# A last addition split between ScalarE and GpSimd in an audio tower kernel

### Which function is being tuned?

```python
h = concat(x.reshape(64, 64, 4, 256).mean(2), fourier_features) @ tok_W.T + tok_b
z = layernorm(h)
q, k, v = split(z @ Wqkv)                       # 16 heads of 16
q, k = unit(rope(q)), unit(rope(k))
h = h + softmax(q @ k.T / 4) @ v @ Wo + bo       # within each sequence of 64 tokens
# FFT, sparse complex product and inverse FFT amount to one real 256x256 matrix (MIX)
h = h + real(ifft(einsum(fft(layernorm(h)), w))) + bias
```

### What does the change do?

The last operation of a tile is done in two. `mixed_scaled` on ScalarE, behind `keys_queries` in the same step, writes the product times the inverse standard deviation to a new SBUF buffer `mixed_sb`. `mixed_added` on GpSimd adds `h1_bf` to it one step later, and the store goes one step later too. What waited for `y` only because `ps_mix` or `g_rs` had to be free now waits for `mixed_ok`. On VectorE `mixed` is gone and `g_statistics` comes behind `normalised`. Each engine gets the first step of its loop by itself: TensorE loops over steps 7 to 30, ScalarE and VectorE over 10 to 29, GpSimd over 11 to 30, SyncE over 7 to 26.

```diff
--- before.py
+++ after.py
@@ -26,7 +26,7 @@
 QK_EPS = 1e-6
 RING = 4
 PAIR = 2
-MIN_AHEAD, MAX_AHEAD = -6, 3
+MIN_AHEAD, MAX_AHEAD = -7, 3
 
 
 def audio_tower(nc, x, w_tok, b_tok, w_qkv, w_o, b_o, w_re, w_im, b_ffn, dft, consts, pos_feat, out):
@@ -116,7 +116,7 @@
         g_bn, g_mv, g_ve, g_rs = (sb(name, [P, RING, width]) for name, width in
                                   (("g_bn", 6), ("g_mv", 2), ("g_ve", 1), ("g_rs", 1)))
         h1T_hi, h1T_lo = sb("h1T_hi", [P, PAIR, C, P], F32R), sb("h1T_lo", [P, PAIR, C, P], F32R)
-        y = sb("y", [P, RING, D])
+        mixed_sb, y = sb("mixed_sb", [P, RING, D]), sb("y", [P, RING, D])
 
         const_in, pos_in, tok_in, qk_in, v_in, o_in, freq_in, rows_in = (
             sem(name) for name in ("const_in", "pos_in", "tok_in", "qk_in", "v_in", "o_in", "freq_in", "rows_in"))
@@ -147,16 +147,17 @@
         attn_mm, h1_ok, h1_bf_ok = sem("attn_mm"), sem("h1_ok"), sem("h1_bf_ok")
         g_bn_ok, g_mv_ok, g_ve_ok, g_rs_ok = sem("g_bn_ok"), sem("g_mv_ok"), sem("g_ve_ok"), sem("g_rs_ok")
         h1T_mm, h1T_hi_ok, h1T_lo_ok = sem("h1T_mm"), sem("h1T_hi_ok"), sem("h1T_lo_ok")
-        y_mm, y_ok = sem("y_mm"), sem("y_ok")
+        y_mm, mixed_ok, y_ok = sem("y_mm"), sem("mixed_ok"), sem("y_ok")
 
         block = ctx.enter_context(nc.Block())
 
         START = -MAX_AHEAD
         END = tiles - MIN_AHEAD
-        FIRST = RING - MIN_AHEAD
-        LAST = FIRST + (tiles - MAX_AHEAD - FIRST) // RING * RING
-
-        def run(eng, order):
+
+        def run(eng, order, first, ahead=0):
+
+            last = first + (tiles - ahead - first) // RING * RING
+
 
             def step(j, s):
                 def at(ahead, job):
@@ -164,12 +165,12 @@
                         job(j + ahead, s + ahead)
                 order(at)
 
-            for j in range(START, FIRST):
+            for j in range(START, first):
                 step(j, j)
-            with eng.Fori(FIRST, LAST - RING + 1, RING) as j:
+            with eng.Fori(first, last - RING + 1, RING) as j:
                 for u in range(RING):
-                    step(j + u, FIRST + u)
-            for j in range(LAST, END):
+                    step(j + u, first + u)
+            for j in range(last, END):
                 step(j, j)
 
         def back(eng, done, n, m, tiles_back):
@@ -209,9 +210,9 @@
 
             def order(at):
                 at(3, load)
-                at(-6, store)
-
-            run(sp, order)
+                at(-7, store)
+
+            run(sp, order, -MIN_AHEAD, MAX_AHEAD)
             for n in range(RING):
                 sp.wait_ge(out_sent[n], 16 * len(range(n, tiles, RING)))
 
@@ -251,7 +252,7 @@
 
             def g_inverse_std(n, m):
                 pool.wait_ge(g_ve_ok, n + 1)
-                back(pool, y_ok, n, m, RING)
+                back(pool, mixed_ok, n, m, RING)
                 nc.gpsimd.tensor_tensor(g_rs[:, m % RING], g_ve[:, m % RING], minus_half[:], ALU.pow).then_inc(g_rs_ok, 1)
 
             def residual(n, m):
@@ -265,6 +266,13 @@
                 back(pool, y_ok, n, m, RING)
                 pool.wait_ge(h1_ok, n + 1)
                 nc.gpsimd.tensor_tensor(h1_bf[:, m % RING], h1[:, m % RING], bf_rows[:], ALU.add).then_inc(h1_bf_ok, 1)
+
+            def mixed_added(n, m):
+                pool.wait_ge(mixed_ok, n + 1)
+                pool.wait_ge(h1_bf_ok, n + 1)
+                if m >= RING:
+                    pool.wait_ge(out_sent[m % RING], 16 * nth_of_buffer(n - RING, m - RING))
+                nc.gpsimd.tensor_tensor(y[:, m % RING, :], mixed_sb[:, m % RING], h1_bf[:, m % RING], ALU.add).then_inc(y_ok, 1)
 
             def rope_cosine(n, m):
                 if m == 0:
@@ -278,6 +286,7 @@
 
             def order(at):
                 at(0, pair_frames)
+                at(-7, mixed_added)
                 at(-2, h_inverse_std)
                 at(0, pooled_frames)
                 at(-1, freq_sums)
@@ -286,7 +295,7 @@
                 at(-5, residual1)
                 at(-1, rope_cosine)
 
-            run(pool, order)
+            run(pool, order, RING - MIN_AHEAD)
 
         @block.scalar
         def _(act):
@@ -413,6 +422,12 @@
                                                 scale=head_mask[:, a:a + 1])
                 last.then_inc(qkT_ok, 1)
 
+            def mixed_scaled(n, m):
+                act.wait_ge(y_mm, n + 1)
+                act.wait_ge(g_rs_ok, n + 1)
+                back(act, y_ok, n, m, RING)
+                nc.scalar.activation(mixed_sb[:, m % RING], ps_mix, ACT.Copy, scale=g_rs[:, m % RING]).then_inc(mixed_ok, 1)
+
             def exps(n, m):
                 act.wait_ge(scores_mm, n + 1)
                 back(act, av_mm, n, m, RING)
@@ -428,6 +443,7 @@
                 at(-2, half_copied)
                 at(0, pT_high)
                 at(-2, keys_queries)
+                at(-6, mixed_scaled)
                 at(-2, values)
                 at(-3, mixing_high)
                 at(-5, h1T_high)
@@ -441,7 +457,7 @@
                 at(-3, o_weight_high)
                 at(-1, norm_ln)
 
-            run(act, order)
+            run(act, order, RING + 6)
 
         @block.vector
         def _(dve):
@@ -622,28 +638,18 @@
                 wait_apart(dve, g_mv_ok, n, pos_ok)
                 nc.vector.tensor_scalar_add(g_ve[:, m % RING], g_mv[:, m % RING, 1:2], LN_EPS).then_inc(g_ve_ok, 1)
 
-            def mixed(n, m):
-                dve.wait_ge(y_mm, n + 1)
-                dve.wait_ge(h1_bf_ok, n + 1)
-                dve.wait_ge(g_rs_ok, n + 1)
-                if m >= RING:
-                    dve.wait_ge(out_sent[m % RING], 16 * nth_of_buffer(n - RING, m - RING))
-                nc.vector.scalar_tensor_tensor(y[:, m % RING, :], ps_mix, g_rs[:, m % RING], h1_bf[:, m % RING, :],
-                                               ALU.mult, ALU.add).then_inc(y_ok, 1)
-
             def order(at):
                 at(-5, attn_added)
                 at(-2, norm_newton)
                 at(-3, den_inverse)
                 at(-3, attn_normalised)
                 at(-2, norm_inverse)
+                at(-2, normalised)
                 at(-5, g_statistics)
-                at(-2, normalised)
                 at(-4, attn_low)
                 at(-1, rope_sine)
                 at(0, qk_centred)
                 at(0, pT_low)
-                at(-6, mixed)
                 at(-2, half_sums)
                 at(-4, o_weight_low)
                 at(-3, mixing_low)
@@ -661,7 +667,7 @@
                 at(0, hT_low)
                 at(0, v_centred)
 
-            run(dve, order)
+            run(dve, order, RING + 6)
 
         @block.tensor
         def _(pe):
@@ -767,7 +773,7 @@
                     pe.wait_ge(half_ok, 2)
                 fore(pe, sin_ok, n, m, 1)
                 back(pe, e_ok, n, m, 1)
-                back(pe, y_ok, n, m, 4)
+                back(pe, mixed_ok, n, m, 4)
                 for c in range(C):
                     for q in range(S):
                         for r in range(R):
@@ -815,7 +821,7 @@
             def mix_product(n, m):
                 fore(pe, e_ok, n, m, 3)
                 fore(pe, o_n_ok, n, m, 3)
-                back(pe, y_ok, n, m, 1)
+                back(pe, mixed_ok, n, m, 1)
                 pe.wait_ge(h1T_lo_ok, n + 1)
                 dense(ps_mix, h1T_hi[:, m % PAIR], h1T_lo[:, m % PAIR], MIX, D).then_inc(y_mm, 1)
 
@@ -836,7 +842,7 @@
                 at(-2, mixing)
                 at(-2, attended)
 
-            run(pe, order)
+            run(pe, order, 7)
 
 
 def kernel(x, L0_tok_W, L0_tok_b, L0_attn_Wqkv, L0_attn_Wo, L0_attn_bo,
```

### Where does the old version spend its time?

One profiled execution on the slowest core, in us unless ns is written; L12 is line 12 of the kernel. 1 busy time (PEld: TensorE's weight loads), 2 busy tenths in 40 slices (PEclk: granted clock), 3 DMA queues, 4 the chain that ended last, 5 costly groups with the idle time before them and its releaser, 6 DMA issues.

```text
span 291.7 us, 12279 instructions
## 1 busy us (share of the span) xinstructions
PE 271.7 (93%) x4506; PEld 234.0 (80%) x4506; DVE 232.4 (80%) x715; ACT 186.0 (64%) x456; POOL 185.2 (63%) x235
## 2 busy tenths in 40 slices
PE   7759988999999999999999999999999999999773
PEld 7448866788888888888888888888888888887663
DVE  0445668889988888888888998888898888888664
ACT  2142666677767677777767766666777776677521
POOL 1554536777776676667777777667777777765422
PEclk9966999999999999999999999999999999999998
DMA  7942210202233222221222232222222200000001
GB/s 230 385 167 74 72 54 25 74 3 93 93 93 92 93 92 95 92 89 52 70 79 76 86 90 90 90 90 90 90 90 92 85 29 21 21 19 21 22 20 54
DMA packets 11553, 24.01 MB, mean 82 GB/s; under 512 B 1340, under 2 KB 7038, under 8 KB 11518
## 3 DMA queue, kind: packets, MB, share of 16 engines
q1 hardware_dynamic: 10032, 22.02, 23.1%
q10 hardware_dynamic: 1486, 1.51, 1.6%
HBM read 19.34 MB, written 4.19 MB: 81 GB/s over the span
## 4 chain that ended last, share of the span: by engine, by line
PE 77%; issue 2%; DVE 1%; ACT 1%; DVEq 0%
PE banks L672 46%; PE banks L678 11%; PE banks L787 11%; PE banks L775 6%; PE banks L798 2%; DVE h1T_lo L531 0%; ACT q_mask L412 0%; DVE qk_n L592 0%; DVE y L631 0%; DVE o_lo L522 0%; ACT h1T_hi L368 0%; ACT o_hi L362 0%; DVE g_mv L619 0%; DVE g_bn L615 0%; DVE g_ve L623 0%
## 5 line engine op out<-in xcount | busy, mean ns | idle before, releaser
L250 POOL TENSOR_TENSOR h_rs<-eps_t,minus_half 128x1 f32<-128x1 f32 x32 | 17.5, 548 | 73.4 <-DVE eps_t L550 73.4
L672 PE MATMUL banks<-w_hi,hT_hi 128*128 128x512 f32 (+1 forms) x128 | 48.8, 381 | 3.2 <-DVE hT_lo L516 2.0
L387 ACT ACTIVATE qk<-banks 128x512 f32<-128x512 f32 x32 | 19.2, 600 | 46.9 <-PE banks L672 46.9
L274 POOL TENSOR_TENSOR by_cos<-qk,const 128x512 f32<-128x512 f32 x32 | 41.2, 1286 | 6.9 <-ACT qk L387 6.9
L231 POOL TENSOR_TENSOR pair_sum<-x_in 128x512 f32<-128x512 f32 x32 | 41.6, 1300 | 6.0 <-DMA x_in<-x 5.9
L419 ACT ACTIVATE e<-banks 128x1024 f32<-128x1024 f32 x32 | 32.9, 1028 | 18.0 <-PE banks L775 18.0
L672 PE MATMUL banks<-w_hi,hT_lo 128*128 128x512 f32 (+1 forms) x128 | 43.4, 339 | 0.0
L672 PE MATMUL banks<-w_lo,hT_hi 128*128 128x512 f32 (+1 forms) x128 | 43.3, 338 | 0.0
L787 PEld LDWEIGHTS banks<-v_one,e 64*64 64x64 f32 x2048 | 33.0, 134 | 5.8 <-issue 5.7
L787 PE MATMUL banks<-v_one,e 64*64 64x17 f32 x2048 | 36.2, 208 | 0.3
L672 PEld LDWEIGHTS banks<-w_hi,hT_hi 128*128 128x128 f32 x128 | 24.2, 189 | 6.8 <-DVE w_lo L449 1.6
(11 more groups left out here) (89 smaller groups left out, 787.0 us busy)
## 6 DMA issues: line engine op xcount, KB each, us to landing
x_in<-x SPq DMA_DIRECT2D x32, 512.0 KB, 3.6
out<-y SPq DMA_DIRECT2D x32, 128.0 KB, 1.7
w_raw<-w_qkv SPq DMA_DIRECT2D x1, 512.0 KB, 5.2
dft_sb<-dft ACTq DMA_DIRECT2D x1, 384.0 KB, 3.5
w_raw<-w_tok ACTq DMA_DIRECT2D x1, 256.0 KB, 5.4
w_raw<-w_qkv SPq DMA_DIRECT2D x1, 256.0 KB, 6.7
w_freq<-w_re ACTq DMA_DIRECT2D x1, 256.0 KB, 8.8
w_raw<-w_o SPq DMA_DIRECT2D x1, 256.0 KB, 9.3
```

The source lines that it names most:

```text
L274: nc.gpsimd.tensor_tensor(by_cos[:, m % PAIR].rearrange("p (h d) -> p h d", d=HD), qk[:, m % PAIR].rearrange("p (h d) -> p h d", d=HD), ro ...
L672: mm = nc.tensor.matmul(ps, a[:, c, :], w[:, c, first:first + width], start=(c == 0 and k == 0), stop=(c == C - 1 and k == 2))
```

### What were the times without the change?

| what | value |
|---|---|
| median of three runs | 292.04 us (291.19 to 292.37) |
| profiled execution, its own time | 293.27 us |
| its span in the trace | 291.7 us |
| TensorE matmul busy | 271.7 us (93%) |
| TensorE weight load busy | 234.0 us (80%) |
| VectorE busy | 232.4 us (80%) |
| ScalarE busy | 186.0 us (64%) |
| GpSimd busy | 185.2 us (63%) |
| mean granted TensorE clock | 0.979 of full speed |

### What happened to the run time?

Run time went up by 2.1%.

The changed kernel takes 297.86 us (297.38 to 298.45), the one before 291.9 us over its four executions beside it: 1.0207 times as long, with a 95% interval of 1.0175 to 1.0239. That is slower, as forecast, but more than twice the forecast loss, and above the stated range. The profiled execution took 297.40 us, with a span of 295.5 us.

The account below looks back on a forecast made before the run. TensorE was taken to bound the middle. Terms 0.7 (middle), 0.7 (drain), 0.8 (end) and 0.6 (returns) summed to 2.8 us, 294.8 from 292.0; since the middle may show nothing, it predicted 294.4 us, between 291.9 and 296.8.

Parts of the forecast that it names:

- VectorE's relief buys nothing, and GpSimd's addition is free: Middle: VectorE loses a 0.47 us operation a step without gain, as TensorE bounds; GpSimd's added 0.74 us falls into idle time.
- The scaling delays the scores by 0.05 us in most steps, 0.7 us over the middle, at most 2: Some 24 middle steps: scores wait for ScalarE's scaling, starting 0.05 us later at most steps; 0 to 2 us, likeliest 0.7.
- Two steps of the drain, 0.7 us: Drain: the scaling, issued about 0.36 us behind q_mask, delays the scores in two steps, 0.7 us.
- The very end, 0.8 us: Last tile: the 0.48 us operation becomes a scaling of about 0.46, handoff of 0.09 and GpSimd addition of 0.74; 0.8 more.
- Longer loops, 0.6 us for two returns more: Loop returns: TensorE's loop goes round six times instead of four, adding 0.6 us; shifted loops may cost some tenths more.
- The way to a faster kernel: Loop returns: relieving VectorE's full queue removes all 0.3 us stalls and some small waits, giving 290.2 us; faster chance 0.11.

### Why the forecast had the sign right and the size wrong

The main cause of the loss: TensorE's attention scores overwrite the PSUM bank in which the mixing product lies, so in every step they wait for whoever reads that product. VectorE had ended its reading 0.58 us ahead of them. Now ScalarE reads it behind its copies of the queries, too late by 0.1 us for the scores of the middle; in the drain the scores start 0.42 us later behind those copies than they did. Three kernels show it. The split alone, without the moved statistics and the longer loops, took 298.1 us against 291.2. With the scaling cut from 256 columns to 16, which ends it 0.2 us earlier, the kernel fell from 297.7 to 294.4 us and the step from 7.90 to 7.79. With the full scaling one place later in ScalarE's list, the same work on every engine, it rose to 306.95 us and the step to 8.26. The changed kernel also moved h1's statistics behind the normalising of the queries and keys on VectorE. That delays TensorE's embedding, just ahead of the scores, by as much, so in 18 of the 25 middle steps it is the embedding that comes late and in six the scaling that the scores wait for. With the statistics put back all 25 wait for the scaling, and the kernel takes 297.7 us all the same.

Point by point:

- *VectorE's relief buys nothing, and GpSimd's addition is free.* Right for the middle. With the scaling cut to 16 columns VectorE is busy for 219.8 us instead of 232.4 and GpSimd makes its whole addition, and the step is 7.79 to 7.80 us, against 7.79 in the kernel before. Of GpSimd's 23.5 us of additions 16.3 came out of its wait for `eps_t` (73.4 to 57.1 us).
- *The scaling delays the scores by 0.05 us in most steps, 0.7 us over the middle, at most 2.* This step failed. The mechanism was right and its term too small, in two ways. The handoff was taken as 0.1 us, rounded from the 0.09 between q_mask, the copies of the queries, and the scores in the drain; from the end of the scaling to the scores it is 0.14 to 0.15 in every trace wherever the scores wait for it. With that, the same reading (a start at 135.81, 0.50 long, the scores of before at 136.36) gives 136.46 and 0.10 us, as measured. And even 0.05 in 24 steps is 1.2 us, not the 0.7 that was put into the sum. Measured: a step of 7.90 instead of 7.79 with the split alone, 2.75 us over 25 steps; 7.92 with the whole change, 3.25. That is 2.5 us above the term, most of the 3.6 us by which the forecast loss of 2.4 us fell short of the measured 6.0.
- *Two steps of the drain, 0.7 us.* About right: from the end of q_mask to the scores it went from 0.09 to 0.51 us, and the last two steps took 7.73 and 7.41 us instead of 7.45 and 7.18, so 0.5 us.
- *The very end, 0.8 us.* Right: from the last mixing product to the end of the last `y` it was 1.46 us and is 2.25.
- *Longer loops, 0.6 us for two returns more.* The size was near, the reason incomplete. A return cost 0.30 us a round in the kernel before and 0.36 in the changed one, so six of them instead of four are 1.0 us more by these prices, and by the two traces the middle lost 0.4 us beyond its 25 steps of 0.13. But with all loops of the changed kernel cut to four rounds it took 297.78 us against 297.86, because a return then costs 0.53. The number of rounds alone doesn't decide.
- *The way to a faster kernel: with VectorE relieved the stalls at the returns vanish.* They did not. VectorE was busy for 11 us less, and each return cost 0.36 us instead of 0.30.
- *The moved statistics.* The forecast didn't price them. Alone, in the kernel before, they cost 2.5 us (293.73 against 291.2, step 7.91): they had filled the gap in which VectorE waited for its own previous result, and without them `pT_lo` reaches TensorE's embedding 0.1 us late. In the whole change they and the scaling delay the same stretch: putting them back took 297.7 us against 297.86. The omission was an error that didn't decide the time.

The terms of the two traces, 3.66 + 0.63 + 0.79 - 0.28, make 4.8 us, while the medians are 6.0 apart (5.1 to 7.0 by the interval). The profiled execution of the kernel before, 293.27 us, was 1.4 us above the median of the others, and that of the changed kernel 0.5 below its own; the start-up differs by 1 us between the two, with a granted clock from 15 to 30 us of 0.66 against 0.77. Another 0.3 us lies outside the spans (1.6 us between span and time before, 1.9 after). The rest is not assigned to a stretch.

By the Trainium skill, PSUM — Partial Sum Buffer, section "PSUM bank collisions raise a hardware error", PSUM is to be guarded by semaphores bank by bank and not by address, since two engines may not be in one bank and quadrant at once. No run here shows what an unguarded access does; what the runs show is the price of the wait when the reader ends late, 0.11 us a step with the split alone.

### What carries over to other kernels?

When a read of PSUM moves to another engine, look at who writes that bank next, and add up, from rows of one step, start of the slot, length and the handoff measured from an operation of that kind; where the slack is 0.05 us, the rounding of the handoff decides. Multiply what is left by the number of steps, and don't shade it down. When several parts of a change each delay the same stretch, undoing one alone may bring nothing: test a part alone in the kernel before as well as undone in the changed one. And an independent operation between two that depend on each other isn't idle filler to be moved freely.

### What did the runs show that was not expected?

- Two delays of 0.11 us a step (the split alone, 6.9 us as a whole kernel) and 0.12 (the moved statistics alone, 2.5 us) added to 0.13 a step, not 0.23.
- A return of the loops cost 0.30, 0.36 or 0.53 us a round, depending on the other jobs and on which engines turn at which step; why was not tried.
- A scaling of 16 columns took 0.29 us where 256 columns took 0.49: over half of it doesn't go away with the size.
- The handoff from ScalarE to TensorE was 0.09 us behind q_mask and 0.14 to 0.15 behind the scaling, in the drain, where TensorE waited for nothing else. Why the two differ was not tried.
